# Decay exponents of the selective scans as differences of running sums instead of one product per position

**Profile.** The page is one execution under the profiler, slowest core; times in us unless marked ns, Lnnn a source line. Parts: engine busy times, 40 slices in busy tenths (PEclk is TensorE's granted clock), DMA queues, the critical chain, the costliest instruction groups (busy, mean ns, idle before and its releaser), DMA issues. The chain is left out here.

```text
span 1094.3 us, 33634 instructions; the slowest of 8 cores (1076.7 to 1094.3 us)
## 1 busy us (share of the span) xinstructions
PE 919.9 (84%) x13858; PEld 810.9 (74%) x13858; DVE 612.9 (56%) x1046; ACT 510.8 (47%) x1111; POOL 503.9 (46%) x543
## 2 busy tenths in 40 slices
PE   2399996979895988899863799999999999898287
PEld 1277775979895874588762699988989888887166
DVE  2523221011124762978995277776777776678395
ACT  2244443434343223777883555544444444442285
POOL 2400000000001305774631499987888887789451
PEclk9999998789996997999966799999999999999689
DMA  9266797798824001146366744565656665563673
GB/s 206 79 181 194 188 202 168 213 207 201 198 58 130 37 1 42 51 128 190 105 172 181 203 115 134 145 185 149 182 157 178 185 176 147 151 169 105 178 196 96
DMA packets 149593, 163.66 MB, mean 150 GB/s; under 512 B 71953, under 2 KB 143345, under 8 KB 147378
## 3 DMA queue, kind: packets, MB, share of 16 engines
q1 hardware_dynamic: 144998, 146.38, 49.3%
q10 hardware_dynamic: 4444, 15.14, 5.6%
HBM read 101.55 MB, written 66.46 MB: 154 GB/s over the span
## 5 line engine op out<-in xcount | busy, mean ns | idle before, releaser
L1683 ACT ACTIVATE sc_e<-sc_ps_diff 128x384 f32<-128x384 f32 x224 | 100.7, 504 | 196.4 <-PE sc_ps_diff L1582 195.7
L1621 PE MATMUL sc_ps_yd<-sc_xdt,sc_m 64*56 64x32 f32 x5376 | 163.1, 214 | 13.4 <-issue 10.0
L1621 PEld LDWEIGHTS sc_ps_yd<-sc_xdt,sc_m 64*56 64x56 f32 x5376 | 149.7, 128 | 29.3 <-issue 16.5
L1582 PE MATMUL sc_ps_diff<-sc_rates,kernel_span_masks 128*128 128x96 bf16 x2352 | 126.0, 211 | 5.5 <-issue 2.4
L1582 PEld LDWEIGHTS sc_ps_diff<-sc_rates,kernel_span_masks 128*128 128x128 bf16 x2352 | 109.1, 101 | 13.7 <-issue 5.5
L1500 POOL TENSOR_TENSOR sc_xdt<-sc_u 128x384 f32<-128x384 f32 x112 | 94.2, 841 | 50.8 <-PE sc_ps_yd L1621 49.9
L110 POOL TENSOR_TENSOR mo_gl<-space,mo_gh 96x1344 fp32r<-96x1344 f32 x1 | 4.4, 4392 | 233.5 <-ACT mo_gh L703 233.5
L1509 POOL TENSOR_TENSOR sc_xdd<-sc_xdt,sc_ecum 128x384 f32<-128x384 f32 x112 | 101.7, 908 | 14.9
L650 ACT COPY tp_o<-tp_ps_op 56x896 f32<-56x896 f32 x36 | 59.4, 1651 | 92.0 <-PE tp_ps_op L605 92.0
L1727 DVE TENSOR_TENSOR sc_m<-sc_e,sc_ps_misc 128x672 f32<-128x672 f32 x112 | 94.2, 841 | 14.3 <-PE sc_ps_misc L1590 14.3
L660 DVE TENSOR_TENSOR space<-tp_ps_tp,space 96x448 f32<-96x448 f32 x42 | 23.5, 613 | 140.4 <-PE tp_ps_tp L615 139.7
(11 more groups left out here) (212 smaller groups left out, 2160.2 us busy)
## 6 DMA issues: line engine op xcount, KB each, us to landing
sc_u<-u SPq DMA_DIRECT2D x112, 178.5 KB
y<-sc_y SPq DMA_DIRECT2D x56, 168.0 KB
first<-sc_y SPq DMA_DIRECT2D x52, 168.0 KB
sc_first<-first SPq DMA_DIRECT2D x52, 168.0 KB
so_y<-y SPq DMA_DIRECT2D x22, 336.0 KB, 8.8
toeplitz<-tables SPq DMA_DIRECT2D x56, 126.0 KB
gated_w<-pr_xo SPq DMA_DIRECT2D x56, 126.0 KB
gated_h<-pr_xo SPq DMA_DIRECT2D x56, 126.0 KB
```

Source lines behind the costliest of these rows:

```text
L1582: ins = pe.matmul(diff_ps[:, t % 2, at * GH:(at + 1) * GH], span_masks.spans(q), rates[g % 2][:, r].rearrange("p x h -> p (x h)"), start=( ...
L1621: ins = pe.matmul(yd_ps[half * HALF:half * HALF + SIDE, cols], m_[P][rows, h], xdt[P][rows, cols], start=True, stop=True)
L1683: act.activation(e[g % 2][:, :, :, at.start:at.stop].rearrange("p x h q -> p (x h) q"), diff_ps[:, t % 2, 0:len(at) * GH].rearrange("p (q ...
```

**Timings so far.**

- time, median of 3 runs (lowest, highest): 1090.69 us (1088.67, 1093.17)
- the profiled execution, span of the slowest core: 1094.3 us
- spans of the 8 cores: 1076.7 to 1094.3 us
- TensorE matmul / weight load busy: 919.9 us (84%) / 810.9 us (74%)
- VectorE / ScalarE / GpSimd busy: 612.9 (56%) / 510.8 (47%) / 503.9 us (46%)
- DMA: 163.66 MB, mean 150 GB/s
- matmuls of the exponents (L1582), 2352 of 96 columns: 126.0 us busy
- exponentials of them (L1683), 224: 100.7 us busy, 196.4 us idle ahead of them

**Task.**

```python
dA = jnp.transpose(dtc, (0, 1, 3, 2)) * A[None, None, :, None]
Acum = jnp.cumsum(dA, axis=-1)
diff = Acum[..., :, None] - Acum[..., None, :]
tri = jnp.tril(jnp.ones((CHUNK, CHUNK), bool))
Lmat = jnp.where(tri, jnp.exp(diff), 0.0)
xdt = xc * dtc[..., None]
Y_diag = jnp.einsum('bcqhn,bcshn,bchqs,bcshp->bcqhp', Cc, Bc, Lmat, xdt)
decay_last = jnp.exp(Acum[..., -1:] - Acum)
states = jnp.einsum('bcqhn,bchq,bcqhp->bchpn', Bc, decay_last, xdt)
chunk_decay = jnp.exp(Acum[..., -1])
...
Y_off = jnp.einsum('bcqhn,bchpn,bchq->bcqhp', Cc, prev, jnp.exp(Acum))
```

**Modification.** The records carry the rate once, as float32, bounded below by -128. The running sums of a group are now made a second time with positions along the free axis (`sums_along`: 16 products whose weights are three copies of the 12 rates and three rows of one), cut into three bf16 pieces by ScalarE and VectorE in turns, and copied by a DMA into the rows of `spread`, which else holds a fixed pattern of -1. A unit's exponents are then, for each half of the heads, one product over 128 rows of the 128x128 identity `own` with `unseen` (-2^100 where a position is later, for both directions), and on top of it one product per direction of `cut` with `spread` over 39 rows, 336 columns each. The exponentials run one unit's half at a time instead of one slice of positions of a group. The sums to and from the chunk's ends are taken from the float32 rates directly. The masks' tensor shrinks from 3840 to 650 words a row.

```diff
-REC = 4
-DT, DA, DA_REST, DA_REST2 = range(REC)
-PIECES = REC - DA
+REC = 2
+DT, DA = range(REC)
+PIECES = 3
+
+
+FADED = -128.0
...
-                dve.tensor_tensor(field(DA), field(DT), rates, ALU.mult).then_inc(rec_done, 1)
-                dve.wait_ge(rec_done, m * 3 + 1)
-                dve.tensor_tensor(field(DA_REST), field(DA), upper_half(field(DA)), ALU.subtract).then_inc(rec_done, 1)
-                dve.wait_ge(rec_done, m * 3 + 2)
-                dve.tensor_tensor(field(DA_REST2), field(DA_REST), upper_half(field(DA_REST)), ALU.subtract).then_inc(rec_done, 1)
+                dve.tensor_tensor(field(DA), field(DT), rates, ALU.mult).then_inc(link_rates, 1)
+                dve.wait_ge(link_rates, m + 1)
+                dve.tensor_scalar(field(DA), field(DA), FADED, None, ALU.max).then_inc(rec_done, 1)
...
-        raw = S.sb2("raw", [128, PAIRS, CHUNKS, PIECES * RW])
+        rates = S.sb2("rates", [128, PAIRS, CHUNKS, HEADS])
+        copies = S.sb2("copies", [128, GROUP, (PIECES + 1) * HEADS])
...
-        rates = S.sb2("rates", [128, PIECES, GROUP, HEADS], dtype=BF16)
-        e = S.sb2("e", [128, GROUP, HEADS, SIDE])
+
+        GQ = GROUP * SIDE
+        CUT_ROWS = PIECES * HEADS
+        ROWS = CUT_ROWS + PIECES
+        spread = S.sb2("spread", [128, HEADS, GROUP, SIDE], dtype=BF16)
+        cut = S.sb2("cut", [128, GROUP, SIDE], dtype=BF16)
+        first_piece, second_piece, beyond_first = S.sb("first_piece", [128, GQ], BF16), S.sb("second_piece", [128, GQ], BF16), S.sb("beyond_first", [128, GQ])
+        own, unseen = S.sb("own", [128, 128], BF16), S.sb("unseen", [128, SIDE], BF16)
+        NE, E_AHEAD = 3, 2
+        e = S.sb2("e", [128, HEADS, SIDE], NE)
...
-        SLICE, FIRST_PART = 7, 4
-        SLICES = 2 * SIDE // SLICE
-        LEAD = SLICES + 2
+        HALF_HEADS = HEADS // 2
+        HALF_E = HALF_HEADS * SIDE
         GH = GROUP * HEADS
         diff_ps = S.ps("diff", [128, 2, 512])
         cum_ps = S.ps("cum", [128, 512])
+        along_ps = cum_ps
...
-                image = u_dram[0].rearrange("(w h) c -> w h c", h=SIDE)[:, :, XW:UW]
+                columns = slice(XW + P * HEADS, XW + (P + 1) * HEADS)
+                image = u_dram[0].rearrange("(w h) c -> w h c", h=SIDE)
                 forwards = image[:, c:c + CHUNKS] if P == 0 else image[c:c + CHUNKS].rearrange("w h c -> h w c")
-                sp.dma_start(raw[g % 2][there, P], forwards).then_inc(rates_in[g % 2], 16)
-                sp.dma_start(raw[g % 2][back, P], backwards(u_dram[1], P, c, CHUNKS)[:, :, XW:UW]).then_inc(rates_in[g % 2], 16)
+                sp.dma_start(rates[g % 2][there, P], forwards[:, :, columns]).then_inc(rates_in[g % 2], 16)
+                sp.dma_start(rates[g % 2][back, P], backwards(u_dram[1], P, c, CHUNKS)[:, :, columns]).then_inc(rates_in[g % 2], 16)
...
             def sums(g):
-                pe.wait_ge(rates_ready, g + 1)
+                pe.wait_ge(beyond_ready, g + 1)
+                for kind in range(SUMS):
+                    ins = pe.matmul(cum_ps[:, kind * GH:(kind + 1) * GH], masks.sums(kind), rates[g % 2][:].rearrange("p t j h -> p (t j h)"), start=True, stop=True)
+                ins.then_inc(summed, 1)
+
+            def sums_along(g):
+
+                pe.wait_ge(copied, g + 1)
+                if g < 2:
+                    pe.wait_ge(one_rows, 2)
+                after(pe, beyond_ready, g)
                 after(pe, ecum_ready, g)
-                for kind in range(SUMS):
-                    for r in range(PIECES):
-                        ins = pe.matmul(cum_ps[:, kind * GH:(kind + 1) * GH], span_masks.sums(kind), rates[g % 2][:, r].rearrange("p x h -> p (x h)"),
-                                        start=(r == 0), stop=(r == PIECES - 1))
-                ins.then_inc(summed, 1)
-
-            def spans(t):
-
-                g = t // SLICES
-                pe.wait_ge(rates_ready, g + 1)
-                after(pe, e_ready, t - 1)
-                for at, q in enumerate(positions(t)):
-                    for r in range(PIECES):
-                        ins = pe.matmul(diff_ps[:, t % 2, at * GH:(at + 1) * GH], span_masks.spans(q), rates[g % 2][:, r].rearrange("p x h -> p (x h)"),
-                                        start=(r == 0), stop=(r == PIECES - 1))
-                ins.then_inc(spanned, 1)
+                for x in range(GROUP):
+                    for d in range(2):
+                        ins = pe.matmul(along_ps[d * HALF:d * HALF + ROWS, x * SIDE:(x + 1) * SIDE], copies[g % 2][part(d), x, 0:ROWS], masks.sums(UPTO)[part(d), d * HALF:d * HALF + SIDE], start=True, stop=True)
+                ins.then_inc(summed_along, 1)
+
+            def differences(n):
+
+                g, x = n // GROUP, place(n)
+                if n == 0:
+                    pe.wait_ge(masked, 2)
+                pe.wait_ge(cut_ready, g + 1)
+                pe.wait_ge(spread_in[g % 2], (g // 2 + 1) * 2 * 16)
+                for half in range(2):
+                    after(pe, e_ready, 2 * n + half - 1)
+                    hs = slice(half * HALF_HEADS, (half + 1) * HALF_HEADS)
+                    pe.matmul(diff_ps[:, half, 0:HALF_E], own[:], unseen[:].unsqueeze(1).to_broadcast([128, HALF_HEADS, SIDE]), start=True, stop=False)
+                    for d in range(2):
+                        rows = slice(d * HALF, d * HALF + ROWS)
+                        ins = pe.matmul(diff_ps[d * HALF:d * HALF + SIDE, half, 0:HALF_E], cut[g % 2][rows, x], spread[g % 2][rows, hs, x], start=False, stop=True)
+                    ins.then_inc(differed, 1)
...
-            sums(0)
-            for t in range(SLICES):
-                spans(t)
+            pe.wait_ge(masks.loaded, 16)
+            pe.wait_ge(blank, BLANKS)
+            sums_along(0)
             turn(0)
             turn(1)
+            sums(0)
+            for n in range(E_AHEAD):
+                differences(n)
             scores(0)
-            for t in range(SLICES, LEAD):
-                spans(t)
             for n in range(UNITS):
                 from_state(n)
                 to_state(n)
                 if n + 1 < UNITS:
                     scores(n + 1)
-                for t in slices_of(n):
-                    spans(t)
-                if n % GROUP == 1 and n // GROUP + 1 < NG:
-                    sums(n // GROUP + 1)
+                if n + E_AHEAD < UNITS:
+                    differences(n + E_AHEAD)
+                if n // GROUP + 1 < NG:
+                    if n % GROUP == 0:
+                        sums_along(n // GROUP + 1)
+                    if n % GROUP == 2:
+                        sums(n // GROUP + 1)
                 if n + 2 < UNITS:
                     turn(n + 2)
                 within(n)
...
-            def take_rates(g):
-                after(act, spanned, (g - 1) * SLICES)
-                after(act, summed, g - 1)
+            def copy_rates(g):
+
+                after(act, summed_along, g - 1)
+                if g == 0:
+                    act.wait_ge(blank, BLANKS)
                 act.wait_ge(rates_in[g % 2], (g // 2 + 1) * PAIRS * 2 * 16)
-                for P in range(PAIRS):
-                    mine = rates[g % 2][:].rearrange("p r (j t) h -> p r j t h", t=PAIRS)[:, :, :, P]
-                    for r in range(PIECES):
-                        at = r * RW + P * HEADS
-                        ins = act.copy(mine[:, r], upper_half(raw[g % 2][:, P, :, at:at + HEADS]))
-                ins.then_inc(rates_ready, 1)
+                act.copy(copies[g % 2][:, :, 0:CUT_ROWS].rearrange("p x (r h) -> p x r h", r=PIECES), rates[g % 2][:].rearrange("p t j h -> p (t j) h").unsqueeze(2).to_broadcast([128, GROUP, PIECES, HEADS])).then_inc(copied, 1)
+
+            def cut_first(g):
+
+                act.wait_ge(summed_along, g + 1)
+                after(act, beyond_ready, g)
+                act.copy(first_piece[:], along_ps[:, 0:GQ]).then_inc(first_cut, 1)
+
+            def cut_second(g):
+                act.wait_ge(beyond_ready, g + 1)
+                after(act, cut_ready, g)
+                act.copy(second_piece[:], beyond_first[:]).then_inc(second_cut, 1)
+
+            def spread_pieces(g):
+
+                act.wait_ge(cut_ready, g + 1)
+                act.wait_ge(patterned, 2)
+                after(act, differed, (g - 1) * GROUP * 2)
+                for d in range(2):
+                    to = slice(d * HALF + CUT_ROWS, d * HALF + ROWS)
+                    act.dma_start(spread[g % 2][to], cut[g % 2][d * HALF:d * HALF + CUT_ROWS]).then_inc(spread_in[g % 2], 16)
...
-            def decays_between(t):
-                g, at = t // SLICES, positions(t)
-                act.wait_ge(spanned, t + 1)
-                done(act, m_ready, (g - 1) * GROUP - 1)
-                act.activation(e[g % 2][:, :, :, at.start:at.stop].rearrange("p x h q -> p (x h) q"),
```

(199 more changed lines are left out.)

2 lines of the change are left out of this document (removed).

**Forecast.** TensorE was taken to set the scans' pace, GpSimd close behind. Per unit, 0.91 - 0.6 - 0.1 gives back 0.2 us, up to 0.4; over 112 units 22 to 45 us. Forecast 1058 us, range 1036 to 1082.

**Effect.** The edit cost 1.5% of the run time.

The changed kernel is slower: the ratio to the kernel before is 1.0148, 95% interval 1.0082 to 1.0215. Its undisturbed executions took 1106.17 and 1110.99 us against 1088.67 to 1094.66 us before. (The median of its four executions is 1118.7 us, since in two of them the cores of one die had a lower granted clock; the ratio leaves these out.) The profiled execution took 1110.99 us, its slowest core 1109.2 us, the eight cores 1096.9 to 1109.2 us.

A forecast was written before the change was run, and what follows sets the result against it.

The forecast's parts named there:

- TensorE sets the pace in the scans, GpSimd close behind: In the scans, about 600 to 1010 us, TensorE's matmul side is busy 95 to 97%; GpSimd 3.0 of a unit's 3.57 us.
- Four steps of 336 columns take about 0.6 us when pairs on quarters overlap, so the block falls from 0.91 to 0.6: In each scan unit, six bf16 products replace 21 matmuls of 96 columns that delay the rest by 0.91 us; about 0.6 expected.
- The float32 sums add 0.1 us a unit: Running sums of each eight-unit group move to f32 and gain 16 small products, about 0.03 us an instruction: 0.1 us a unit.
- GpSimd holds a unit at 3.05 us or more: In the scans GpSimd keeps its work, so a unit cannot go under about 3.05 us.
- The start of the scans is about even: Before the first unit, 16 slices of exponentials give way to copies, cuts, a small DMA and two fills: about even.
- The stage before gains a microsecond or two: Before the scans, VectorE loses one pass of 0.56 us per block group, worth a microsecond or two.
- The prediction's warning: Scans: products on quarters not overlapping, f32 sums a microsecond per group more, PE waiting for cuts: about 1100 us; slower 0.08.

**Why the prediction was wrong.**

Forecast was a gain of about 33 us (1058 us, at least 1036 and at most 1082). It came out 1.5% slower, 1106 to 1111 us against 1089 to 1095 us.

**The main cause** is that the mask is one product on the whole 128x128 array, while the differences added to it run as pairs (one product for each direction) on quarters of the array, in turns: mask, pair, mask, pair. At each change from one to the other the next weight load doesn't start with the product before, as it does without a change, but stands idle for 0.15 us first, and a step of 336 columns takes 0.25 us instead of 0.145. A unit's exponents, its block, thus occupy TensorE for 1.01 us, more than the 0.91 us of the 21 products that they replace. With the mask too done on quarters, as two products, and nothing else changed, the block took 0.67 us, the 112 units 368.1 us instead of 405.1, and the kernel 1070.25 to 1076.39 us, 1.7% faster than before the change. With the whole-array products kept and both of a unit put ahead of its pairs, the units took 383.3 us and the kernel 1086.55 us. The Trainium skill, in TensorEngine Tiling (Array Packing) under Key Properties, says that changing the tiling mode drains TensorE; the traces agree, at 0.10 to 0.11 us a change in the rows and 0.08 to 0.10 us in the time of the units.

Step by step:

- *TensorE sets the pace in the scans, GpSimd close behind.* Right. After the change TensorE's matmul side is busy 99.9 us in 100, and with the sums along positions, 0.88 us, done twice in 13 of the 14 groups of eight units, the units took 10.8 us longer, where 13 x 0.88 = 11.4 us.
- *Four steps of 336 columns take about 0.6 us when pairs on quarters overlap, so the block falls from 0.91 to 0.6.* This step failed. The rate and the overlap were right (0.145 us a step where neighbours are of one kind, both products of a pair at once), and without changes four steps would be 4 x 0.145 = 0.58 us. But the sum priced products one by one, from blocks in which neighbours were all of one kind, and put no price on going from one kind to the other. The four changes more that every unit has, at 0.10 to 0.11 us each, make the block 1.01 us: a loss of 0.10 us where a gain of 0.3 us was forecast.
- *The float32 sums add 0.1 us a unit.* The size was off. In a group of eight units the sums along positions take 0.88 us and the others 0.97 us where 0.51 us was spent before; less 0.16 us that the steps beside them are shorter, that is 1.18 us a group, 0.15 us a unit, 15 us over 13 groups against the 11 us forecast. This is the second part of the loss.
- *GpSimd holds a unit at 3.05 us or more.* Never reached: in the changed kernel a unit takes 3.62 us (405.1 / 112), and 3.29 us with the mask on quarters, where GpSimd is busy 89 to 92 us in 100.
- *The start of the scans is about even.* It grew by 3.0 us. Its new chain ends in a small DMA that is issued late: on the slowest core its data was finished at 612.21 us, but it also waits for a fill of the second buffer, which the first group does not use, and is issued 2.95 us later. TensorE's first mask then starts 7.9 us after the first of the two issues. What an earlier issue would give back wasn't tried.

The start in rows of the timeline after, VectorE's last cut and its fill, the DMA's issue, and TensorE's first mask, which waits for its data:

```profile
611.52 0.69 DVE L1785 SCALAR_TENSOR_TENSOR sc_cut<-sc_second_piece,kernel_scan_masks,sc_beyond_first 128x448 bf16<-128x448 bf16 x1 [0.63 <-ACT sc_second_piece L1692]
612.12 2.95 DVE L1836 CAST sc_spread<-kernel_scan_masks 128x5376 bf16<-128x5376 f32 x1
...
615.16 1.64 ACTq L1701 DMA_DIRECT2D sc_spread<-sc_cut  x2
...
623.02 0.44 PE L1600 MATMUL sc_ps_diff<-sc_unseen,sc_own 128*128 128x336 bf16 x1 [10.06 <-DMA sc_spread<-sc_cut]
```

- *The stage before gains a microsecond or two.* The scans start 5.1 us earlier (mean of the cores). Which of the smaller records, the smaller masks' load and the VectorE pass left out brings it wasn't tried.

The sum that the rows give afterwards: 112 x 0.10 = 11 us for the block, 15 us for the sums, and 112 x 0.04 = 4.5 us since the transpose behind the block, now entered from quarters, is followed by `within` 0.26 us later and not 0.22. That makes 31 us, of which the units show 18.1. The rest was idle time before: in the units the matmul side stood still for 14.3 us in the kernel before and for 1.8 us in the changed one (means of the cores), 12.5 us less, and 31 - 12.5 = 18.5. Most of those gaps were "issue", with nothing in the profile that TensorE waited for (7.6 us in ten gaps between 700 and 900 us); what caused them, and why the changed kernel has none, stays open.

The prediction's warning named a slower end near 1100 us, from three things together. Its size was right by luck, as its main part did not happen: the products on quarters do overlap. Nor does TensorE wait for the chain of cuts and the DMA once the units run: none of its waits between 700 and 900 us names it. The remaining part came about: the sums cost more than a microsecond a group, 1.18 us more than before. The cost of changing between whole array and quarters was not in it.

**What to carry to other kernels.**

Count on TensorE not only products and columns but also how often neighbouring products change between the whole array and quarters of it; here each change costs about 0.10 us, as much as some 220 columns at 0.45 ns. Try to keep all products of a block in one shape, even if that makes them more in number (two on quarters for one on the whole array was faster here), or at least to sort them by shape. A matmul side that is 100% busy is no proof that its time goes into products: the same products in another order took 22 us less.

**What the runs showed of the hardware.**

- Between products that are all on quarters, or all on the whole array, a weight load of 0.10 us runs under the product before, and 336 bf16 columns take 0.145 us from start to start; at a change between the two the weight load stands idle 0.15 us (0.27 us where the load before it could start early), and the step takes 0.24 to 0.26 us, in both directions. Going from 64 to 39 rows, both on quarters, costs nothing (0.14 us a step).
- Two bf16 products with 39 or 64 rows on diagonally opposite quarters run together (a pair of 336 columns each took 0.33 us to its end, a single one 0.32 us), and moving operands that are a broadcast or strided stream as fast as the 96-column blocks did: 0.43 ns a column against 0.91 us / 2016 = 0.45 ns.
- The Trainium skill, in Trainium Kernel Development and Optimization under Performance Expectations, calls the matmul side's busy time a bad measure of distance from the limit and the weight load's a good one. The traces agree on the first: it rose from 96 to 99.9 us in 100 as the kernel got slower, while the load side's fell from 88 to 77.
